# A gated recurrence with mixture-of-experts FFN: the cn product of the recurrence in full fp32 instead of three split products

## The diff under test

A (transposed and scaled) is kept as one fp32 tile `whole_a`, and `addend_a` multiplies it with the unsplit fp32 `cn`: 4 matmuls in the program in place of 12. The functions `cn_high` (ScalarE), `cn_low` (GpSimd, and VectorE for the first two tiles) and the low part of A in the set-up go away with their calls; the numbers of set-up semaphores move by one. `blend`, which writes cn, waits for the product of the tile before instead of for its two parts.

```diff
-        for n in ("inp", "gate", "bm", "a"):
+        whole_a = sb("whole_a", [P, KC, D])
+        for n in ("inp", "gate", "bm"):
             split[n] = (sb(f"{n}_hi", [P, KC, D], F32R), sb(f"{n}_lo", [P, KC, D], F32R))
...
-                pe.wait_ge(cn_hi, k.n(a))
-                pe.wait_ge(cn_lo, k.n(a))
-                feature_product(flat(rec[a % 2][:, :, :]), "a", cn_s[a % 2], False).then_inc(ac_done, 1)
+                pe.wait_ge(cn_ready, k.n(a))
+                for oc in range(KC):
+                    for kc in range(KC):
+                        last = pe.matmul(rec[a % 2][:, oc, :], whole_a[:, kc, oc * P:(oc + 1) * P], cn[a % 2][:, kc, :],
+                                         start=False, stop=(kc == KC - 1), skip_group_check=True)
+                last.then_inc(ac_done, 1)
...
-            pe.wait_ge(setup_dve, 8)
+            pe.wait_ge(setup_act, 6)
+            pe.wait_ge(setup_dve, 7)
             addend_bm(0, first)
             addend_a(0, first)
...
-            def cn_high(a, k):
-                act.wait_ge(cn_ready, k.n(a))
-                act.copy(flat(cn_s[a % 2][0][:, :, :]), flat(cn[a % 2][:, :, :])).then_inc(cn_hi, 1)
...
-            act.mul(flat(split["a"][0][:, :, :]), bank[5][:, :], -0.5 * PSCALE).then_inc(setup_act, 1)
+            act.mul(flat(whole_a[:, :, :]), bank[5][:, :], -0.5 * PSCALE).then_inc(setup_act, 1)
             act.mul(flat(a16[0][:, :, :]), bank[5][:, :], 0.5 * PSCALE).then_inc(setup_act, 1)
-            cn_high(0, first)
...
                 if k.has(a - 1):
-                    dve.wait_ge(cn_hi, k.n(a - 1))
-                    dve.wait_ge(cn_lo, k.n(a - 1))
+                    dve.wait_ge(ac_done, k.n(a - 1))
                 dve.scalar_tensor_tensor(out=flat(cn[a % 2][:, :, :]), in0=flat(gt[a % 2][:, :, :]), scalar=-1.0,
...
             blend(0, first)
-            dve.wait_ge(setup_act, 7)
-            dve.scalar_tensor_tensor(out=flat(split["a"][1][:, :, :]), in0=bank[5][:, :], scalar=-0.5 * PSCALE,
-                                     in1=flat(split["a"][0][:, :, :]).bitcast(F32),
-                                     op0=ALU.mult, op1=ALU.subtract).then_inc(setup_dve, 1)
-            cn_low(0)
...
-            def cn_low(a, k):
-                pool.wait_ge(cn_hi, k.n(a))
-                low(flat(cn_s[a % 2][1][:, :, :]), flat(cn[a % 2][:, :, :]), flat(cn_s[a % 2][0][:, :, :]).bitcast(F32), cn_lo)
```

More of the change, by code:

```diff
@@ L152, in gated_layer @@
         cn = one("cn", [P, KC, TOK])
-        cn_s = [(sb("cn_hi", [P, KC, TOK], F32R), sb("cn_lo", [P, KC, TOK], F32R))] * 2
         state = two("state", [P, KC, TOK])
@@ L225, in gated_layer @@
         inp_done, gate_done = sem("inp_done"), sem("gate_done")
-        gt_ready, inp_ready, cn_ready, cn_hi, cn_lo = (sem(n) for n in ("gt_ready", "inp_ready", "cn_ready", "cn_hi_ready", "cn_lo_ready"))
+        gt_ready, inp_ready, cn_ready = sem("gt_ready"), sem("inp_ready"), sem("cn_ready")
         bias_in = sem("bias_in")
@@ L602, in _ @@
             last.then_inc(setup_pe, 1)
-            pe.wait_ge(setup_dve, 8)
+            pe.wait_ge(setup_act, 6)
+            pe.wait_ge(setup_dve, 7)
             addend_bm(0, first)
             addend_a(0, first)
-            pe.wait_ge(setup_dve, 9)
+            pe.wait_ge(setup_dve, 8)
             recurrence(0, 0, first)
@@ L798, in bias_set @@
                 if k.static and a == 1:
-                    act.wait_ge(setup_dve, 8)
+                    act.wait_ge(setup_dve, 7)
                 if k.has(a - 2):
@@ L808, in wo_preset @@
                 if k.static and c == 0:
-                    act.wait_ge(setup_dve, 11)
+                    act.wait_ge(setup_dve, 10)
                 if k.has(c - 1):
@@ L843, in gate_tanh @@
                 last.then_inc(gt_ready, 1)
-            def cn_high(a, k):
-                if not k.has(a):
-                    return
-                act.wait_ge(cn_ready, k.n(a))
-                if k.has(a - 1):
-                    act.wait_ge(ac_done, k.n(a - 1))
-                act.copy(flat(cn_s[a % 2][0][:, :, :]), flat(cn[a % 2][:, :, :])).then_inc(cn_hi, 1)
             def x_normalised(f, k):
@@ L925, in _ @@
             tanh_step(0, 3, first)
-            cn_high(1, first)
             x_normalised(2, first)
@@ L989, in iteration @@
                 tanh_step(i, 2, k)
-                if ahead:
-                    cn_high(a, k)
                 if not ahead:
@@ L1022, in iteration @@
                     act.copy(flat(xn2_s[c % 2][0][:, :, :]), bank[B_T2][:, :]).then_inc(xn2_hi, 1)
-                if not ahead:
-                    cn_high(a, k)
                 if ahead:
@@ L1267, in _ @@
             gated_state(0, 3, first)
-            cn_low(1)
             weight_max("w1", W1, 16)
@@ L1360, in iteration @@
                     if k.static and d == 0:
-                        dve.wait_ge(setup_dve, 10)
+                        dve.wait_ge(setup_dve, 9)
                     dve.wait_ge(chosen_ready, k.n(d))
@@ L1531, in _ @@
             low(flat(split["w1"][1][:, :, :]), flat(raw_wide["w1"][:, :, :]), flat(split["w1"][0][:, :, :]), wide_lo)
-            def cn_low(a, k):
-                if not k.has(a):
-                    return
-                pool.wait_ge(cn_hi, k.n(a))
-                if k.has(a - 1):
-                    pool.wait_ge(ac_done, k.n(a - 1))
-                low(flat(cn_s[a % 2][1][:, :, :]), flat(cn[a % 2][:, :, :]), flat(cn_s[a % 2][0][:, :, :]).bitcast(F32), cn_lo)
             def iteration(i, k):
@@ L1561, in iteration @@
                     w2_low(0)
-                    cn_low(a, k)
                 if k.has(c):
```

## What the kernel has to compute

```python
def step(carry, xs):                      # 128 steps, one after the other
    r, state = carry
    r = decay * r + kt * vt
    retained = (qt * r).reshape(B, D)
    inp = retained @ Wi.T + bi
    gate = sigmoid(inp @ Wg.T + bg)
    blended = gate * state + (1.0 - gate) * inp
    state = tanh(blended @ A.T + inp @ Bm.T)
    return (r, state), state @ Wo.T + bo
...
x = x + tanh(g_xattn) * recurrence(layernorm(x))
x = x + tanh(g_ffn) * ffn(layernorm(x))   # shared path + 8 experts, top 2 weighted
```

## The kernel as it stood

| quantity | before |
|---|---|
| time, median of 3 runs | 514.4 us (514.19 to 514.98) |
| profiled execution, its own time | 515.2 us |
| profiled execution, span in the trace | 513.4 us |
| TensorE matmuls busy | 482.4 us, 94% |
| VectorE busy | 422.7 us, 82% |
| ScalarE busy | 221.2 us, 43% |
| GpSimd busy | 122.7 us, 24% |
| mean granted TensorE clock (1 = full) | 0.977 |

### Profiler output for the unedited kernel

One profiled execution on the slowest core, in us unless ns is written; L12 is line 12 of the kernel. 1 busy time (PEld: TensorE's weight loads), 2 busy tenths in 40 slices (PEclk: granted clock), 3 DMA queues, 4 the chain that ended last, 5 costly groups with the idle time before them and its releaser, 6 DMA issues.

```text
span 513.4 us, 12634 instructions
## 1 busy us (share of the span) xinstructions
PE 482.4 (94%) x4574; PEld 365.5 (71%) x4574; DVE 422.7 (82%) x1438; ACT 221.2 (43%) x516; POOL 122.7 (24%) x149
## 2 busy tenths in 40 slices
PE   5977668999999999999999999999999999989996
PEld 4865556687777777787877777777778787756562
DVE  3788774989798888889898989888888979696966
ACT  3665567344353444453543535444535343233120
POOL 3001472231222212221312222122222131121210
PEclk8998788999999999999999999999999999999999
DMA  7772002020302002020202020110210101000001
GB/s 162 192 214 60 1 1 62 1 63 23 63 2 63 20 25 57 20 61 20 61 20 61 8 63 11 45 37 20 61 41 2 42 2 30 14 2 22 20 1 41
DMA packets 46064, 22.05 MB, mean 43 GB/s; under 512 B 35665, under 2 KB 39377, under 8 KB 46033
## 3 DMA queue, kind: packets, MB, share of 16 engines
q1 hardware_dynamic: 45904, 21.65, 16.7%
q0 software_dynamic: 128, 0.00, 0.1%
HBM read 17.45 MB, written 4.19 MB: 42 GB/s over the span
## 4 chain that ended last, share of the span: by engine, by line
PE 80%; DVE 10%; ACT 2%; issue 2%; POOL 0%; DVEq 0%; ACTq 0%
PE bank L466 35%; PE bank L455 24%; PE rec L455 8%; PE rec L480 5%; PE rec L485 3%; PE bank L524 1%; PE bank L512 1%; DVE u_hi L1088 1%; DVE u_full L1090 1%; DVE acc L1106 1%; DVE acc L1109 1%; PE bank L624 1%; DVE w2max L1060 1%; PE bank L747 1%; DVE x L1178 1%
## 5 line engine op out<-in xcount | busy, mean ns | idle before, releaser
L777 ACT ACTIVATE state<-rec 128x64 f32<-128x64 f32 x128 | 36.6, 286 | 178.1 <-PE rec L485 177.5
L466 PE MATMUL bank<-w_hi,hid_hi 128*128 128x512 f16 x256 | 97.4, 380 | 2.5 <-DVE acc L1109 1.7
L466 PE MATMUL bank<-w_lo,hid_hi 128*128 128x512 f16 x256 | 97.1, 379 | 0.0
L466 PE MATMUL bank<-w_hi,hid_lo 128*128 128x512 f16 x256 | 97.1, 379 | 0.0
L1088 DVE SCALAR_TENSOR_TENSOR u_hi<-gt,state 128x64 f16<-128x64 f32 x127 | 36.9, 291 | 53.7 <-ACT state L777 53.0
L1109 DVE SCALAR_TENSOR_TENSOR acc<-bank,wts,acc 128x256 f32<-128x256 f32 x128 | 62.0, 484 | 4.6
L1106 DVE SCALAR_TENSOR_TENSOR acc<-bank,wts,acc 128x256 f32<-128x256 f32 x128 | 60.7, 474 | 1.6 <-PE bank L466 1.5
L480 PE MATMUL rec<-u_hi,a_hi 128*128 128x32 f16 x512 | 47.6, 194 | 10.5 <-DVE u_hi L1088 10.5
L480 PEld LDWEIGHTS rec<-u_hi,a_hi 128*128 128x128 f16 x512 | 38.1, 98 | 20.4 <-DVE u_hi L1088 12.9
L480 PE MATMUL rec<-u_hi,a_lo 128*128 128x32 f16 x512 | 47.5, 194 | 0.0
L466 PEld LDWEIGHTS bank<-w_hi,hid_lo 128*128 128x128 f16 x256 | 25.0, 98 | 30.2
(11 more groups left out here) (223 smaller groups left out, 1391.7 us busy)
## 6 DMA issues: line engine op xcount, KB each, us to landing
x_sb<-in_x_dram SPq DMA_DIRECT2D x16, 256.0 KB, 3.3
c_sb<-in_ctx_dram SPq DMA_DIRECT2D x64, 64.0 KB, 3.0
xr_sb<-in_x_dram SPq DMA_DIRECT2D x16, 256.0 KB, 3.4
out_dram<-acc SPq DMA_DIRECT2D x16, 256.0 KB, 2.5
raw_w<-in_L_ffn_w_dram SPq DMA_DIRECT2D x8, 256.0 KB, 4.6
raw_sh<-n_L_ffn_w_shared_in_dram SPq DMA_DIRECT2D x1, 512.0 KB, 6.3
raw_w<-in_L_ffn_w_shared_dram SPq DMA_DIRECT2D x1, 512.0 KB, 6.7
raw_Wi<-in_L_xattn_Wi_dram SPq DMA_DIRECT2D x1, 256.0 KB, 3.3
```

The costliest lines, as they stand in the source:

```text
L466: last = pe.matmul(dst, a[:, kc, s * P:(s + 1) * P], w(part, kc), start=first, stop=(kc == KC - 1 and a is a_lo), skip_group_check=True)
L777: act.activation(step_of(state[i % 2], t), step_of(rec[i % 2], t), ACT.Tanh, scale=1.0 / PSCALE).then_inc(st_ready[t], 1)
```

## Timing with the edit

The kernel now needs 0.76% more time.

The changed kernel takes 518.35 us (median; 517.67 to 519.28), the kernel before 514.45 us beside it. The ratio is 1.0076, with a 95% interval of 1.006 to 1.0092: slower by 3.9 us. Timed again it took 517.76 us against 514.71 us, ratio 1.0053 (1.0033 to 1.0072), 3.1 us.

A forecast was written before the change was run, and what follows sets the result against it. The prediction took TensorE to bound the kernel where the change acts. From 514.4 us it added 3.5 us for the dense tiles and took off 0.4 us for the set-up: 517.5 us, range 515.6 to 519.0.

The forecast's parts named there:

- TensorE's queue bounds the late tiles: Late tiles: no idle row between cn product, W1 products and next step, so time added to TensorE's queue delays that step.
- four fp32 matmuls cost 1.72 us: cn product, each tile: 1.72 us, read from the set-up's BmT composition, against 1.51 us for twelve fp32r, 0.21 us more.
- The prediction's other figure, nearer 0.28 us: cn product, each tile: added time if the first of the twelve fp32r matmuls had come without its late start.
- the sum took 3.5 us for the dense tiles: The 13 to 14 tiles where TensorE is dense: added cost of 2.7 to 3.9 us, entered as 3.5 us.
- the copies and subtractions were off the path: ScalarE's copy and GpSimd's subtraction: mostly off the path, ahead of the product, on engines 43% and 24% busy.
- about 0.4 us would come back in the set-up: Set-up: VectorE no longer makes low parts of A and cn ahead of Bm's, for which TensorE waited 0.39 us.
- the rival, a pace set by the loop of tanh and u: Steps: added 0.2 to 0.3 us per tile falls into u_hi waits, giving 514.0 us; little weight, chance of faster 0.07.

## Afterwards

### Why the prediction came out, and which of its terms were off

The main cause of the slowdown is TensorE's time for the cn product in the dense tiles. Four full-fp32 matmuls of 256 columns hold its queue 1.81 us where twelve fp32r matmuls held it 1.51 us, and each of 13 tiles is 0.28 us longer, 3.7 us together. Exchanging the product alone, with the whole split still made, took 518.77 us against 514.41 us (ratio 1.0078, 1.0055 to 1.01); taking the split away and keeping twelve matmuls took 513.55 us (ratio 0.9991, 0.9977 to 1.0006), with no growth from tile to tile.

That TensorE's queue bounds the late tiles, and that what is added there delays the next step: right. The first tanh of tiles 3 to 15 slips by 0.28 us per tile in all three traces of the changed kernel, and in these tiles the profile lists no wait of TensorE, before or after.

That four fp32 matmuls cost 1.72 us, read from the same shape in the set-up: nearly right. In the set-up the cn product takes 1.73 us; behind a recurrence step of f16 matmuls it takes 1.81 us, because the second of its eight instructions follows the first there after about 0.29 us and not 0.22 us; the first fp32r matmul of the twelve had been late in the same way (0.20 us and not 0.12 us). So the difference is 0.3 us and not 0.21 us. The prediction's other figure, nearer 0.28 us, was the good one, but for another reason than it gave: the late start did not go away, both forms have it. That the sum took 3.5 us for the dense tiles, where 3.7 us were measured, is in this part luck. An fp32 matmul runs as two instructions of about 0.215 us, a split fp32r product as three of 0.119 us: 0.43 against 0.36 us. The Trainium skill's page "FP8 and Floating Point Precision", section "TensorE Precision Notes", says that true FP32 takes four passes through the array; the trace agrees in the time, though it shows two instructions: 0.43 us is four times 0.108 us, and one f16 matmul of 256 columns takes 0.109 us.

That the copies and subtractions were off the path and that about 0.4 us would come back in the set-up: right for the dense tiles, too small for the start. The wait of 0.39 us ahead of the Bm product did go, but the low part of the second tile's cn, 0.69 us on VectorE, also stood ahead of a step's u in tile 0, where VectorE sets the pace, and the prediction had nothing for it: two steps of that tile are 0.7 us closer together in all five traces without the split. Measured from one and the same point of the set-up, the second tile begins 1.1 to 1.2 us earlier in these five, so the term is about 1.15 us and not 0.4 us. The clock is not needed for it: between 36 and 44 us the mean granted clock was 0.79 in the kernel before and 1.00 in the changed one, but the kernel with the split left out and a single product of four fp32r matmuls gained as much at 0.79.

What the prediction did not have is the clock. It fell in the last tile in two of three traces of the changed kernel, for 1.65 us each, and in the set-up of all kernels by amounts that differ from one execution to the next. In the pair of traces without the fall in the last tile the change costs 2.5 us of span (3.7 us in the dense tiles less 1.2 us at the start); with it, 4.2 us by the sum of these. The measured 3.9 and 3.1 us lie between the two, so it is in part luck that the medians (518.35 and 517.76 us) came near the forecast 517.5 us: two unforeseen terms of opposite sign, more gained at the start and the late fall. The fall does not need the fp32 product: the kernel with a single product of four fp32r matmuls had it too, for the same 1.65 us. The kernel before, with two traces, had none, nor had the two kernels with only the product exchanged or only the split gone, with one trace each; whether the changed kernel draws it more often stays open.

That the rival, a pace set by the loop of tanh and u, deserved little weight: right in this direction only. The margin is thin: with the low parts left out and a cn product 0.95 us shorter than before (four fp32r matmuls), the tiles became only 0.09 us shorter and the kernel took 514.03 us in one execution, the late fall of the clock in it, because TensorE then waits for VectorE to release a bank.

### What to carry to other kernels

Compare the forms of a product by the distance of starts in the place where they will stand: one fp32 matmul (0.43 us for 256 columns) is dearer than three fp32r ones (0.36 us), whatever the number of matmuls in the program says, and the removed split earns nothing where its engines were idle. A queue that is dense in the profile passes an added cost on in full but need not give a saving back: what stands ready when it gets shorter has to be looked for, here a bank that VectorE still reads, 0.1 us behind. For changes of a few us take several traces and compare the same event tile by tile: the steady slope is the change; a jump may be the clock's, as in the last tile here, or a piece of work that went away, as in tile 0, and the granted clock and the other engines' rows of that stretch tell which.

### What the runs showed of the hardware

In a late tile of the kernel before, with the same 256 columns, an fp32r matmul follows the one before after 0.119 us (ten distances, 444.49 to 445.68 us) and an f16 one after 0.109 us (22 distances, 445.92 to 448.32 us). The weight load of the fp32r one lasts about 199 ns, of the f16 ones 97 to 101 ns:

```profile
L455 PEld LDWEIGHTS bank<-xn_hi,sh_hi 128*128 128x128 f16 x128 | 12.9, 101 | 1.7
...
L455 PEld LDWEIGHTS rec<-cn_hi,a_hi 128*128 128x128 f32 x64 | 12.8, 199 | 0.0
```

These are groups of the kernel before (busy us, mean ns, idle before). The Trainium skill's page "TensorE: Matmul & The Clock Gate", section "Weight-path perf modes — Fast Weight Load (FWL) and DoubleRow", says that the fast weight load applies to 128 weights of a type other than FP32; the rows agree, with half the time for f16. That the clock can fall in one execution and not in the next, after the same idle stretch of TensorE (0.70 us busy of 2 us), was not expected: 0.50 against 1.00 between 464 and 466 us, in two executions of the changed kernel.
